# Top-k search in full tiles: 26 of 128 rows in place of 32 of 100, with the keys of four batches made first

## The diff under test

A batch has 4 heads of 100 rows, which are 400 rows. They are laid out as three tiles of 128 rows and a rest of 16 rows (all of the last head); the rests of four batches share one tile, 16 rows each for two such groups, so that 24 whole and 2 rest tiles replace 32. A query tile can now cross heads, so the queries stand zero-padded in `Qp`, and the contraction has 128 rows. A rest tile adds up four products, one for each batch's keys. The keys of batches 0 to 3 are made while the rows of `x` are turned, ahead of the queries, scores and tables; those of 4, 5 and 6 in the third and fourth pair's turn, and those of 7 ahead of the second rest tile. The loops over batches become a static schedule over 13 pairs. `fold` moves to the fifth to twelfth pair. Some buffers share space with others, and their loads stand elsewhere: the zero fill, the skip row and the first context rows after the queries, the value weights after the tables, the FiLM constants after the last scores.

```diff
-        S = c.sb("S", [T, H0, J])
+        S = c.sb("S", [128, SLOTS, J])
+        Qp = c.sb("Qp", [128, B, H0 * T])
+        Qr = c.sb("Qr", [128, 4 * 128])
+        KT = G.film[:, 0:4 * J].rearrange("p (b j) -> p b j", b=4)
...
+        whole = lambda lo, hi: [(b, i) for b in range(lo, hi) for i in range(3)]
+        tiles = whole(0, 1) + [(0, REST)] + whole(1, 4) + [(4, REST)] + whole(4, B)
+        pairs = [list(range(n, min(n + 2, len(tiles)))) for n in range(0, len(tiles), 2)]
+        last = lambda b: 3 if b == 0 else tiles.index((b, 2))
+        ends = {last(b) // 2: b for b in range(B)}
+        folds = {b + 4: b for b in range(B)}
...
 # SyncE
+            for b in range(1, 3):
+                sp.wait_ge(*PK("k", b - 1))
+                load_columns(b)
+            sp.dma_start(dft[:], I["dft_fold"]).then_inc(s_dft, 16)
+            sp.wait_ge(*V("far"))
...
+            for b in range(3, 5):
+                sp.wait_ge(*PK("k", b - 1))
+                load_columns(b)
+            sp.wait_ge(*P("q1"))
...
+            for p in range(len(pairs)):
+                if p == 2:
+                    for b in (4, 5):
+                        sp.wait_ge(*PK("k", b))
+                        load_columns(b + 1)
+                if p == 3:
+                    sp.wait_ge(*PK("k", 6))
+                    load_columns(7)
...
 # VectorE
+            def search(p):
+                for n in pairs[p]:
+                    dve.wait_ge(*GM(f"m{n}"))
+                    if n >= SLOTS:
+                        dve.wait_ge(*GK(f"d{n - SLOTS}"))
+                        dve.wait_ge(*AE(f"sum{n - SLOTS}"))
...
+                    if r == 0 and p - 1 in ends:
+                        diagonals(ends[p - 1])
...
 # ScalarE
+            early_keys = {2: (4, 5), 3: (6,)}
+            for p in range(2, len(pairs)):
+                exponentials(p)
+                if p - 1 in ends:
+                    copy_context(ends[p - 1])
+                if p + 2 < len(pairs):
+                    for n in pairs[p + 2]:
+                        if first(n):
+                            mask(mask_of(n))
+                    scores(p + 2)
+                for b in early_keys.get(p, ()):
+                    keys(b)
+                if p in folds:
+                    folded(folds[p])
+                if p in ends:
+                    copy_weights(ends[p])
...
 # TensorE
             def keys(b):
                 pe.wait_ge(s_ct, 16 * b + 16)
+                if b:
                     pe.wait_ge(*AK("k1", b - 1))
...
-                        ins = pe.matmul(pss[0:T, h % 2, i, 0:361], QTb[32 * h:32 * h + 32, :],
-                                        KT[32 * h:32 * h + 32, i * 361:(i + 1) * 361], start=True, stop=True,
-                                        tile_position=(32 * h, 0))
+                        cols = slice(i * 361, (i + 1) * 361)
+                        if part == REST:
+                            for u in range(4):
+                                ins = pe.matmul(pss[:, n % 2, i, 0:361], Qr[:, 128 * u:128 * u + 128], KT[:, u, cols],
+                                                start=u == 0, stop=u == 3)
+                        else:
+                            ins = pe.matmul(pss[:, n % 2, i, 0:361], Qp[:, b, 128 * part:128 * part + 128], KT[:, b % 4, cols],
+                                            start=True, stop=True)
...
-            turn_tensor(pe, P, AX, lambda b: VX(f"centred{b}"), G.N, pt, G.ident)
             pe.wait_ge(s_w, 32)
-            keys(0, first=True)
+            keys(0)
+            for b in range(B):
+                pe.wait_ge(*VX(f"centred{b}"))
+                if b >= 2:
+                    pe.wait_ge(*AX(f"turned{b - 2}"))
+                turn_one(pe, P, G.N, pt, G.ident, b)
+                if b in (2, 4, 6):
+                    keys(b // 2)
             pe.wait_ge(*AX(f"turned{B - 1}"))
...
+            for p in range(2):
+                scores(p)
             for t in range(ND - 1):
+                table_turns(t)
                 tables(t)
-            keys(1, second=True)
-            scores(1, some=pairs[0])
+            scores(2)
+            table_turns(ND - 1)
+            scores(3)
             tables(ND - 1)
-            scores(1, some=pairs[1])
             response()
...
-            fold(0)
-
-            with pe.Fori(1, B - 1) as b:
-                keys(b + 1)
-                use(b - 1)
-                scores(b + 1)
-
-                fold(b)
+            early_keys = {2: (4, 5), 3: (6,)}
+            for p in range(1, len(pairs)):
+                if p > 1 and p + 2 < len(pairs):
+                    scores(p + 2)
+                for b in early_keys.get(p, ()):
+                    keys(b)
+                if p in folds:
+                    fold(folds[p])
+                if p in ends:
+                    use(ends[p])
```

More of the change, by code:

```diff
@@ L27 @@
 NS = 64
+SLOTS = 4
+NCOL = 3 * B + 2
+REST = 3
 NFREQ = T + 1
@@ L259, in stage_front @@
         VM, AMN = Steps(c.sem("second_norm"), ["b0", "b1", "b2", "b3"] + measure_names("")), Steps(c.sem("second_norm_root"), ["std"])
-        heads, pairs, rounds = range(H0), ((0, 1), (2, 3)), range(TOPK // 8)
+        rounds = range(TOPK // 8)
+        whole = lambda lo, hi: [(b, i) for b in range(lo, hi) for i in range(3)]
+        tiles = whole(0, 1) + [(0, REST)] + whole(1, 4) + [(4, REST)] + whole(4, B)
+        pairs = [list(range(n, min(n + 2, len(tiles)))) for n in range(0, len(tiles), 2)]
+        group = lambda n: (tiles[n][0], tiles[n][1] == REST)
+        groups = list(dict.fromkeys(group(n) for n in range(len(tiles))))
+        mask_of = lambda n: groups.index(group(n))
+        first = lambda n: n == 0 or group(n) != group(n - 1)
+        rest_col = lambda b: 3 * B + b // 4
+        col = lambda n: rest_col(tiles[n][0]) if group(n)[1] else 3 * tiles[n][0] + tiles[n][1]
+        slot = lambda n: n % SLOTS
+        last = lambda b: 3 if b == 0 else tiles.index((b, 2))
+        ends = {last(b) // 2: b for b in range(B)}
+        folds = {b + 4: b for b in range(B)}
         P = Steps(c.sem("x_turned"), turn_names() + ["q0", "q1"])
@@ L264, in stage_front @@
         PK = Steps(c.sem("keys"), ["k"])
-        PS = Steps(c.sem("scores"), [f"s{h}" for h in heads])
+        PS = Steps(c.sem("scores"), [f"s{n}" for n in range(len(tiles))])
+        AQ = Steps(c.sem("rest_queries"), ["A", "B"])
         PU = Steps(c.sem("used"), ["a", "c"], ahead=1)
@@ L268, in stage_front @@
         AF = Steps(c.sem("folded_copied"), ["f01", "f2"])
[L269 to L272, removed]
+        AM = Steps(c.sem("mask_made"), [f"m{i}" for i in range(len(groups))])
+        AK = Steps(c.sem("keys_copied"), ["k0", "k1"])
+        AS = Steps(c.sem("scores_copied"), [f"s{n}" for n in range(len(tiles))])
+        AE = Steps(c.sem("exponentials"), [f"{k}{n}" for n in range(len(tiles)) for k in ("all", "left", "sum")])
         AU = Steps(c.sem("used_copied"), ["a", "a5", "c"], ahead=1)
[L274 to L278, removed]
+        VS = Steps(c.sem("search"), [f"{k}{r}_{n}" for p in pairs for r in rounds for k in "mr" for n in p])
+        VN = Steps(c.sem("neg_max"), [f"n{p}" for p in range(len(pairs))])
+        VD = Steps(c.sem("diagonals"), [f"{k}{b}" for b in ["r0", 0, 1, 2, 3, "r4", 4, 5, 6, 7] for k in ("rz", "w", "d")])
+        GM = Steps(c.sem("masked"), [f"m{n}" for n in range(len(tiles))])
+        GK = Steps(c.sem("kept"), [f"d{n}" for n in range(len(tiles))])
         block = c.block()
-        one = lambda b: bass.ds(b, 1)
         def response_bank(e):
@@ L329, in _ @@
                 sp.dma_start(dst[:], I[n]).then_inc(s_fc, 16)
[L330 to L341, removed]
         @block.gpsimd
         def _(pool):
[L345 to L364, removed]
+            def mask(p):
+                for n in pairs[p]:
+                    pool.wait_ge(*AM(f"m{mask_of(n)}"))
+                    pool.wait_ge(*AS(f"s{n}"))
+                    pool.tensor_tensor(S[:, slot(n), :], S[:, slot(n), :], maskb[:, mask_of(n) % 2, :], ALU.add).then_inc(*GM.done(f"m{n}"))
@@ new lines, in keep @@
+            def keep(p):
+                for n in pairs[p]:
+                    pool.wait_ge(*AE(f"left{n}"))
+                    if n >= SLOTS and not group(n - SLOTS)[1]:
+                        pool.wait_ge(*PU("a", tiles[n - SLOTS][0]))
+                    half = group(n) == (4, True)
+                    rows = slice(64, 128) if half else slice(0, 128)
+                    if half:
+                        pool.wait_ge(*GK(f"d{n - 1}"))
+                        pool.wait_ge(*GM(f"m{pairs[p + 1][-1]}"))
+                    dst = KR[rows, :] if group(n)[1] else KEPT[:, slot(n), :]
+                    pool.tensor_tensor(dst, S[rows, slot(n), :], R[rows, slot(n), :], ALU.subtract).then_inc(*GK.done(f"d{n}"))
+                    if half:
+                        pool.wait_ge(*GK(f"d{n}"))
@@ L368, in _ @@
```

(152 more changed lines are left out.)

212 lines of the change are left out of this document (124 added, 88 removed).

## What the kernel has to compute

```python
Q = (x_text @ Wq).reshape(Bb, Tt, H, DH)
K = (x_vision @ Wk).reshape(Bb, Gg, H, DH)
scores = jnp.einsum('bthd,bghd->bhtg', Q, K) / np.sqrt(DH).astype(np.float32)
scores = jnp.where(vision_mask[:, None, None, :], scores, -jnp.inf)
topv, topi = jax.lax.top_k(scores, K_TOP)          # K_TOP = 32 of 722
probs = jax.nn.softmax(topv, axis=-1)
attn = jnp.zeros_like(scores).at[bi, hi, ti, topi].set(probs)
attn_mean = attn.mean(axis=1)                      # over the four heads
V = x_vision @ Wv
c_t = jnp.einsum('btg,bgd->btd', attn_mean, V)
c_t = c_t * text_mask[..., None]
# ... c_t drives a FiLM modulation around an S4D convolution, an MLP,
# ... a top-1 mixture of experts, a second attention and a top-2 mixture
```

## Baseline

| what | value |
|---|---|
| median of three runs | 2020.06 us |
| the profiled execution, own time | 2023.2 us |
| its span in the trace | 2021.4 us |
| mean granted TensorE clock | 0.865 of full speed |
| TensorE busy | 1667.0 us (82%) |
| VectorE busy | 736.6 us (36%) |
| ScalarE busy | 512.1 us (25%) |
| GpSimd busy | 241.2 us (12%) |

### Profiler output for the unedited kernel

How to read it: one execution, slowest core, us unless ns; L and a number is a source line. 1 busy time by engine, 2 the same in 40 slices (tenths; PEclk the granted TensorE clock), 3 DMA queues, 4 the chain that set the end, 5 groups by cost and what they waited for, 6 DMA issues and landing times. The chain is left out here.

```text
span 2021.4 us, 23706 instructions
## 1 busy us (share of the span) xinstructions
PE 1667.0 (82%) x8164; PEld 1262.0 (62%) x8165; DVE 736.6 (36%) x1589; ACT 512.1 (25%) x1137; POOL 241.2 (12%) x278
## 2 busy tenths in 40 slices
PE   4487878789989994699994999899729978988892
PEld 2476756663359994577762444455427778988882
DVE  6995599956560223000004444234320000000003
ACT  2134444420012221122211333345302212122210
POOL 0002343430020000100001000122030000000003
PEclk9555988769989996799996999689858989989996
DMA  6500223121020022799924000100254415455503
GB/s 176 192 1 22 85 88 97 45 106 52 0 83 1 1 84 90 279 333 308 322 69 161 16 16 8 29 0 0 75 178 184 183 57 198 167 202 201 201 19 114
DMA packets 91442, 224.65 MB, mean 111 GB/s; under 512 B 11176, under 2 KB 24888, under 8 KB 82593
## 3 DMA queue, kind: packets, MB, share of 16 engines
q1 hardware_dynamic: 84129, 204.33, 29.1%
q0 software_dynamic: 7168, 18.45, 2.9%
HBM read 198.99 MB, written 23.76 MB: 110 GB/s over the span
## 5 line engine op out<-in xcount | busy, mean ns | idle before, releaser
L1757 PE MATMUL pair_ph<-g_XT,slot_W 128*128 128x240 f32 (+6 forms) x1024 | 197.2, 358 | 42.3 <-issue 42.3
L1757 PEld LDWEIGHTS pair_ph<-g_XT,slot_W 128*128 128x128 f32 x1024 | 184.2, 203 | 54.8 <-issue 44.4
L1766 PE MATMUL pair_py<-g_NY,slot_W 128*128 128x240 f32 (+6 forms) x1024 | 182.1, 340 | 4.3 <-ACT g_NY L1712 3.2
L1766 PEld LDWEIGHTS pair_py<-g_NY,slot_W 128*128 128x128 f32 x1024 | 171.5, 190 | 14.9 <-ACT g_NY L1712 5.2
L1676 DVE TENSOR_SCALAR g_NY<-pair_py,pair_b2e 128x240 f32<-128x240 f32 (+6 forms) x32 | 13.9, 434 | 405.4 <-PE pair_py L1766 405.4
L1512 PE MATMUL ffn_py<-slot_W,g_XT 128*125 128x512 f32 x256 | 111.9, 595 | 0.7 <-issue 0.5
L1424 DVE TENSOR_TENSOR ffn_Y<-ffn_py,ffn_b2r 125x512 f32<-125x512 f32 x8 | 5.5, 691 | 247.5 <-PE ffn_py L1512 247.5
L1712 ACT ACTIVATE g_NY<-pair_ph,pair_b1e 128x240 f32<-128x240 f32 (+6 forms) x128 | 55.5, 434 | 142.9 <-PE pair_ph L1757 142.8
L1098 PE MATMUL mlp_ph<-g_XT,slot0a_W 128*128 128x200 f32 x512 | 90.2, 337 | 0.7 <-ACT g_XT L1032 0.7
L1458 ACT ACTIVATE g_XT<-ffn_ph,ffn_b1e 128x125 f32<-128x125 f32 x128 | 46.7, 365 | 166.2 <-PE ffn_ph L1493 166.2
L1098 PEld LDWEIGHTS mlp_ph<-g_XT,slot0a_W 128*128 128x128 f32 x512 | 87.9, 193 | 1.0 <-issue 1.0
(11 more groups left out here) (357 smaller groups left out, 2765.5 us busy)
## 6 DMA issues: line engine op xcount, KB each, us to landing
slot_W<-in_e_w_dram SPq DMA_DIRECT2D x28, 4096.0 KB, 23.5
slot0a_W<-in_e_w_dram SPq DMA_DIRECT2D x4, 4096.0 KB, 23.2
slot0a_W<-in_ctxT_dram SPq DMA_DIRECT2D x8, 1083.0 KB, 9.8
slot0a_rows<-in_ctx_dram SPq DMA_DIRECT2D x8, 960.0 KB
rows<-slot0a_W SPq DMA_DIRECT2D x1, 6400.0 KB
pair_XE<-rows SPq DMA_DIRECT2D x8, 768.0 KB, 4.5
results<-pair_Y POOLq DMA_DIRECT2D x8, 768.0 KB, 4.1
front_Wf<-in_Wf_dram SPq DMA_DIRECT2D x8, 512.0 KB, 3.5
```

What stands on the lines that cost most here:

```text
L1757: ins = pe.matmul(ph[:, f % 4, 0:w], W1[:, k, f * 128:(f + 1) * 128], XET[:, k, 0:w], start=k == 0, stop=k == KD - 1)
L1766: ins = pe.matmul(py[:, m % 2, 0:w], W2[:, f, m * 128:(m + 1) * 128], HT[:, f, 0:w], start=f == 0, stop=f == KF - 1)
```

## Measured

Run time went down by 0.56%.

| what | before | after |
|---|---|---|
| median of 12 runs | 2021.01 us (2016.31 to 2027.44) | 2009.55 us (2004.90 to 2016.98) |
| ratio after to before | | 0.9944, 95% interval 0.9930 to 0.9959 |
| profiled execution, span | 2021.4 us | 2005.9 us |
| VectorE busy | 736.6 us | 697.2 us |
| TensorE busy | 1667.0 us | 1688.1 us |

The change makes the kernel 0.56% faster, by 11.5 us of the medians and 15.5 us of the two profiled spans. The last search ends 33.4 us earlier; 12.0 us of that are gone when the first FiLM product begins, and 5.9 more at the end.

A forecast was written before the change was run, and what follows sets the result against it. VectorE was taken to bound the search from 227.14 us; the front stage would end at 249 + 174 = 423 us against 417, 6 later, less perhaps 2, later stages unchanged: 2024 us, range 1998 to 2046.

The forecast's parts named there:

- The saving of three pairs, 41 us: VectorE's search: 26 tiles in place of 32 remove three pairs of about 13.7 us each, about 41 us.
- The keys as a serial chain ahead of the tables: Front, one CT buffer: each key product waits for a 9.7 us load; turns start at about 113 us, 43 later.
- The 2 us for the later zero fill: End of the front stage: perhaps 2 us taken off the 6 us delay because the zero fill comes later.
- From the fifth pair to the end of the search 174 us: VectorE: nine pairs and six sets of diagonals need about 145 us, plus 29 us of stall, where 189.8 were spent.
- its stall of 29 us: Keys 4 to 7 as second serial chain, about 16 us a link; searches cover some 34 us of about 63.
- The stages behind the search unchanged: After the front stage: the film and expert stages were taken as unchanged.
- The rival of slower, 2042 us by half clock: TensorE at half clock through longer keys, scores and rest tiles, both chains stretched: 2042 us; chance of slower 0.32.

## Review

### Why the prediction missed: the front chain was sized by a shared load, and the way behind the search was taken as unchanged

The forecast was 2024 us with no change the likeliest, within 1998 to 2046 us. The kernel took 2009.55 us, inside the range, but faster than before by 0.56%, which is beyond the interval of the ratio.

**The cause of the measured outcome.** Three of sixteen pairs of searches are gone from VectorE, which sets the pace from the fifth pair on. With three pairs searched twice, all else as changed, the last search ended 40.8 us later and the kernel was 41 us slower. The rest of the change takes about 29 us back (with those three pairs searched twice the kernel is 1.45% slower than the one before). Two costs are shown. A second buffer for the context columns, so that their loads no longer wait for the keys before, makes the changed kernel 12 us (by the ratios, with a wide interval) to 18 us (by the spans) faster. The FiLM constants loaded ahead of the last context rows make it 10 to 12 us faster. A third cost, the products of the last two batches back to back on TensorE, lengthens the way from the last search to the first FiLM product by 8.6 us in a profile where TensorE ran at its lower clock (34.6 us against 26.0); in one at the full clock that way was 20.3 us.

**The saving of three pairs, 41 us: right.** One MAX8 or MATCH_REPLACE8 over 722 columns takes 0.9 us on 128 rows as on 100.

**The keys as a serial chain ahead of the tables, 16 us a link, so that keys 3 end near 86 us, the table turns start at about 113 us and the fifth pair at 249 us: this step failed.** Measured were 62.0, 80.0 and 214.4 us. The chain of product and load is there, as said, but a link was priced at 9.7 us for the load. That was the time of a load issued 1.4 us behind another of the same size; alone it lands in 5.1 us, so each link cost 11 to 12 us in place of 16. That makes 15 us over three links. The first keys also start at 24.7 us, not at 33.4, since they now stand ahead of the turns of `x`. Queries, scores and the rest tile took 18 us in place of the 27 that I assumed without a row. These three make the 33 us by which the turns came earlier. The 2 us for the later zero fill stood in no row either. With the fill put back ahead of the key loads the keys of batch 1 wait 32.0 us and the kernel is 25 us slower; but the chain was drawn free of the fill, so this is not among the causes of the miss.

**From the fifth pair to the end of the search 174 us: right to 5 us,** 169.1 measured, and its stall of 29 us was 25.2 us in four waits. Its reason, keys that wait in series for their columns, holds for the smaller part: with a second buffer for the columns only 6.7 us of this stretch go (9.9 us more go ahead of it). Waits of 5.5 and 4.7 us stay ahead of two pairs, whose scores queue on a TensorE that has no gap above 1.0 us there, behind a batch's products of weights and context and behind the keys. So that the sum came out near is partly luck. Which other order of these products would take the waits away was not tried.

**The stages behind the search unchanged: missed.** The way from the last search to the first FiLM product grew from 26.0 to 38.0 us. The loads of the FiLM constants moved behind those of the last context rows in a queue that runs in order; I read their own condition (the last scores, made at 361 us) and not what stands ahead of them (a wait until 392.7 us). About 6 us of the 12 are this wait, 6.6 us of idle time on TensorE where 0.8 is usual; the rest are the products for the last batch, which start later behind the batch before and are longer. So the errors had opposite signs: some 35 us too late at the fifth pair, 5 more at the end of the search, 12 too early from there, net 27 us at the FiLM product. That the time lay inside the range owes something to this.

**The rival of slower, 2042 us by half clock: did not come.** The granted clock was 0.67 from 66 to 120 us, where it had been 0.50, and 0.61 to 200 us, where it had been 0.54. Part of its mechanism was there: the keys in front took 5.4 to 7.0 us a batch, against 3.8 us later at the full clock, and from 384 to 422 us the clock was 0.51.

**Open.** From the first FiLM product to the end the changed kernel took 1584.3 us, the two profiles of the kernel before 1578.5 and 1582.2. The two differ by 3.7 us with one and the same kernel; 2 us or so stay unexplained.

### What to carry to other kernels

A load's time to landing belongs to what was issued just ahead of it: before it prices a serial chain, look in the issuing queue for its neighbours, and ask what the change moves out of its way. Where an engine is paced by instructions whose time hangs on columns and not on rows (1.73 us for two tiles on 100 rows as on 128), filling all 128 rows takes whole instructions off its path; here 41 us were saved and 29 lost again to loads with one buffer, to an in-order queue in which a load was put behind a later wait, and to the order of TensorE's work. When a load shares space with something used late, give it its place by the moment its space is free, not by the end of the program text.

### What the runs showed of the hardware

TensorE's granted clock in one and the same place differed between executions: the same 36 products took 8.01 us at a clock of 0.51 in the changed kernel and 4.26 us at 1.00 with only a load moved, though in both TensorE had been busy before with the same products at a granted clock of 1.00 (3.87 of 4.00 us up to 384 us in the one, 4.00 of 4.00 us up to 386 us in the other). This hid half of a wait in one profile: 6.6 us of idle time there were 14.5 to 14.7 us where the products ran at the full clock. A load of 1083 KB landed in 4.9 to 5.3 us alone, in 7.9 us issued 0.4 us behind another of its size, in 9.7 us issued 1.4 us behind two that together have its size, and in 33.2 us behind 8.4 MB. The Trainium skill ("TensorE: Matmul & The Clock Gate", Part 1) says that the array's clock is passed or halved by how busy the engine has been of late; these two runs show that nearly the same work can meet either level, so a wait beside such products is better priced from more than one profile.
